# First layer of a graph network: first keys loaded ahead of the weights, one tile counted in the prologue turn, transposes moved within a turn

## What was changed

The load of the first keys is issued ahead of the weights, and the weights ahead of the second keys. The first tile is counted in the prologue turn, ahead of VectorE's wait for the weights; TensorE and ScalarE wait for the weights in turn 0 and no longer ahead of the prologue turn. In every turn the node rows of the next pair are copied at the turn's start, and transposed and copied in its middle, where they had been handled at its end.

```diff
--- before.py
+++ after.py
@@ -1057,13 +1057,17 @@
 
             @block.sync
             def _(s):
+                def weights():
+                    for to, of in loads:
+                        s.dma_start(to, of).then_inc(s_w, 16)
+
                 for to, of in bias:
                     s.dma_start(to, of).then_inc(s_row, 16)
-                for to, of in loads:
-                    s.dma_start(to, of).then_inc(s_w, 16)
 
                 def body(it):
                     for i in range(2):
+                        if i == 1 and first(it):
+                            weights()
                         if not isinstance(it, int):
                             s.wait_ge(s_cnt, (it * 2 + i - 1) * HT)
                         s.dma_start(keyb[:, i, :], g.keyrow.rearrange("k e -> (k e)")[
@@ -1072,8 +1076,6 @@
 
             @block.scalar
             def _(s):
-                s.wait_ge(s_w, 16 * len(loads))
-
                 def roots(it, dve, name, act, i):
                     for j in J:
                         dve.wait(s, it, name, j)
@@ -1096,7 +1098,12 @@
                         ins.then_inc(act.sem, 1)
 
                 def body(x, a, b, c, d):
+                    if x is not None:
+                        for j in J:
+                            s.activation(xs[:, j, :], g.xflat[:, bass.ds((x * 2 + j) * F, F)], ACT.Copy).then_inc(act_x.sem, 1)
                     if a is not None:
+                        if first(a):
+                            s.wait_ge(s_w, 16 * len(loads))
                         roots(a, dve_a, "var1", act_a, 0)
                     if d is not None:
                         for j in J:
@@ -1106,12 +1113,14 @@
                         normal(a, dve_a, "nm1", act_a, 0)
                     if c is not None:
                         affine(c, pe_c, "h2T", act_c, 1)
+                    if d is not None:
+                        for j in J:
+                            s.activation(g.xflat[:, bass.ds((d * 2 + j) * F, F)], y[:, j, :], ACT.Copy).then_inc(act_d.sem, 1)
                     if x is not None:
                         for j in J:
-                            s.activation(xs[:, j, :], g.xflat[:, bass.ds((x * 2 + j) * F, F)], ACT.Copy).then_inc(act_x.sem, 1)
+                            pe_x.wait(s, x, "xT", j)
+                            s.activation(xT[:, j, :], big[0][j][:, 0:P], ACT.Copy).then_inc(act_x.sem, 1)
                     if d is not None:
-                        for j in J:
-                            s.activation(g.xflat[:, bass.ds((d * 2 + j) * F, F)], y[:, j, :], ACT.Copy).then_inc(act_d.sem, 1)
                         for j in J:
                             pe_d.wait(s, d, "x12", j)
                             s.activation(g.yflat[:, bass.ds((d * 2 + j) * F, F)], small[j][:, 0:F], ACT.Copy)
@@ -1120,10 +1129,6 @@
                     if b is not None:
                         roots(b, dve_b, "var2", act_b, 1)
                         normal(b, dve_b, "nm2", act_b, 1)
-                    if x is not None:
-                        for j in J:
-                            pe_x.wait(s, x, "xT", j)
-                            s.activation(xT[:, j, :], big[0][j][:, 0:P], ACT.Copy).then_inc(act_x.sem, 1)
                     if c is not None:
                         roots(c, dve_c, "vary", act_c, 2)
                     if a is not None:
@@ -1132,9 +1137,6 @@
 
             @block.tensor
             def _(t):
-                t.wait_ge(s_w, 16 * len(loads))
-                t.wait_ge(s_row, 16 * len(bias) + ROWS)
-
                 def transposed(it, act, name, of, pe):
                     for j in J:
                         act.wait(t, it, name, j)
@@ -1154,6 +1156,9 @@
 
                 def body(x, a, b, c, d):
                     if a is not None:
+                        if first(a):
+                            t.wait_ge(s_w, 16 * len(loads))
+                            t.wait_ge(s_row, 16 * len(bias) + ROWS - 1)
                         for j in J:
                             act_x.wait(t, a, "xT", j)
                             t.matmul(big[0][j][:, :], one3[:, :], pieces[:, row1], start=True, stop=False)
@@ -1171,6 +1176,8 @@
                     if b is not None:
                         second(b, 0)
                     if d is not None:
+                        if first(d):
+                            t.wait_ge(s_row, 16 * len(bias) + ROWS)
                         for j in J:
                             act_d.wait(t, d, "yT", j)
                             t.matmul(small[j][:, 0:F], yT[:, j, :], w12[:, 0, :], start=True, stop=False)
@@ -1178,6 +1185,12 @@
                             t.matmul(small[j][:, 0:F], yT[:, j, :], neg2[:, :], start=False, stop=True)
                             t.matmul(small[j][:, F:2 * F], yT[:, j, :], w12[:, 1, :], start=True, stop=True
                                      ).then_inc(pe_d.sem, 1)
+                    if x is not None:
+                        for j in J:
+                            act_x.wait(t, x, "xs", j)
+                            if a is not None:
+                                act_a.wait(t, a, "n1", j)
+                            t.transpose(big[0][j][:, 0:P], xs[:, j, :], g.ident[:, :]).then_inc(pe_x.sem, 1)
                     if b is not None:
                         second(b, 1)
                     if c is not None:
@@ -1190,12 +1203,6 @@
                                 ins = t.matmul(small[j][:, 0:F], hT[1][:, j, k * P:(k + 1) * P], wcls[:, k, :],
                                                start=False, stop=k == KD - 1)
                             ins.then_inc(pe_c.sem, 1)
-                    if x is not None:
-                        for j in J:
-                            act_x.wait(t, x, "xs", j)
-                            if a is not None:
-                                act_a.wait(t, a, "n1", j)
-                            t.transpose(big[0][j][:, 0:P], xs[:, j, :], g.ident[:, :]).then_inc(pe_x.sem, 1)
                     if a is not None:
                         if c is not None:
                             act_c.wait(t, c, "h2T", 1)
@@ -1223,20 +1230,20 @@
                     row(v.scalar_tensor_tensor(out=pieces[:, :], in0=part[:, i, :], scalar=g.ident[0:3, i:i + 1],
                                                in1=pieces[:, :], op0=ALU.mult, op1=ALU.add))
                 row(v.memset(eps[:, :], EPS))
-                v.wait_ge(s_w, 16 * len(loads))
-                row(v.tensor_scalar(neg2[:, :], w12[:, 1, :], -1.0, None, ALU.mult))
-                assert done[0] == 16 * len(bias) + ROWS
-
                 def body(x, a, b, c, d):
                     ch = {n: Chain(v, s_chain[n], 0 if it is None else it, LINKS[n])
                           for n, it in zip("xabc", (x, a, b, c))}
-                    counted = [0]
+                    counted = [HT if first(a) else 0]
 
                     def count(n):
 
-                        if a is None:
-                            return
-                        for c in range(counted[0], counted[0] + n):
+                        if a is not None:
+                            n = min(n, 2 * HT - counted[0])
+                            counted_of(a, range(counted[0], counted[0] + n))
+                            counted[0] += n
+
+                    def counted_of(a, which):
+                        for c in which:
                             i, k = divmod(c, HT)
                             tile = (a * 2 + i) * HT + k
                             if k == 0:
@@ -1256,7 +1263,6 @@
                                 v.tensor_tensor(move[:, :], move[:, :], g.other[:, at], ALU.bitwise_and).then_inc(s_cv, 1)
                                 v.wait_ge(s_cv, (a * 2 + i) * 4 + 3)
                                 v.tensor_tensor(g.place[:, at], g.place[:, at], move[:, :], ALU.bitwise_xor).then_inc(s_cv, 1)
-                        counted[0] += n
 
                     def stats(ch, dve, j, i, x):
 
@@ -1286,6 +1292,11 @@
                         for j in J:
                             v.scalar_tensor_tensor(out=agg[:, j, :], in0=low[:, j, :], scalar=-HALFBIG, in1=low[:, j, :],
                                                    op0=ALU.is_gt, op1=ALU.mult).then_inc(dve_x.sem, 1)
+                        if first(x):
+                            counted_of(x, range(HT))
+                            v.wait_ge(s_w, 16 * len(loads))
+                            row(v.tensor_scalar(neg2[:, :], w12[:, 1, :], -1.0, None, ALU.mult))
+                            assert done[0] == 16 * len(bias) + ROWS
                     count(9)
                     if b is not None:
                         pe_b.wait(v, b, "h2", 0)
```

## What the kernel has to compute

```python
def _graph_conv(x, src, dst, ew, W_rel, b_rel, W_root):
    msg = x[src] * ew[:, None]
    agg = jax.ops.segment_max(msg, dst, num_segments=N)
    agg = jnp.where(jnp.isfinite(agg), agg, 0.0)
    return agg @ W_rel.T + b_rel + x @ W_root.T
...
h = _graph_conv(x, src, dst, ew, Wrel1, brel1, Wroot1)
h = jax.nn.relu(_layernorm(h, g1, b1))
h = _graph_conv(h, src, dst, ew, Wrel2, brel2, Wroot2)
h = jax.nn.relu(_layernorm(h, g2, b2))
return h @ Wcls.T + bcls
```

## The kernel as it stood

| what | value |
| --- | --- |
| time, median of 3 runs | 5126.43 us (5126.01 to 5128.35) |
| the profiled execution | 5127.16 us, span 5125.2 us |
| VectorE (DVE) busy in the span | 3333.7 us, 65% |
| TensorE (PE) busy in the span | 3778.5 us, 74% |
| GpSimd (POOL) busy in the span | 2911.9 us, 57% |
| first engine work of the first layer | 1407.38 us (issue of the bias loads) |
| counting on VectorE | 850 columns, from 1428.2 us to 2056.3 us |

### One profiled run, no edit

How to read it: one execution, slowest core, us unless ns; L and a number is a source line. 1 busy time by engine, 2 the same in 40 slices (tenths; PEclk the granted TensorE clock), 3 DMA queues, 4 the chain that set the end, 5 groups by cost and what they waited for, 6 DMA issues and landing times. The chain is left out here.

```text
span 5125.2 us, 87712 instructions
## 1 busy us (share of the span) xinstructions
PE 3778.5 (74%) x18006; PEld 2578.7 (50%) x18007; DVE 3333.7 (65%) x9875; ACT 1447.6 (28%) x3473; POOL 2911.9 (57%) x2917
## 2 busy tenths in 40 slices
PE   0377777777678888599779988998988983555563
PEld 0266666666534444355446655555555552444441
DVE  5688888888788888423232244554544446788878
ACT  0255555555444444100000022222222221000012
POOL 1477777777457777777600017777777770333334
PEclk9856656565688888699989985555555555999996
DMA  5577777777433332399666636666666663655530
GB/s 103 146 251 246 251 249 252 250 250 249 160 123 97 97 97 88 77 200 201 136 193 203 203 105 173 176 179 172 178 174 176 177 158 73 163 143 142 143 102 25
DMA packets 1057653, 843.57 MB, mean 165 GB/s; under 512 B 546808, under 2 KB 952812, under 8 KB 1044022
## 3 DMA queue, kind: packets, MB, share of 16 engines
q1 hardware_dynamic: 785634, 597.46, 38.9%
q0 software_dynamic: 98096, 176.73, 13.5%
q10 hardware_dynamic: 173844, 68.53, 5.5%
HBM read 601.34 MB, written 167.28 MB: 150 GB/s over the span
## 5 line engine op out<-in xcount | busy, mean ns | idle before, releaser
L2302 POOL DMA_INDIRECT ring<-xl_rows,idx x896 | 896.4, 1000 | 788.5 <-DVE idx L2381 513.8
L413 POOL DMA_INDIRECT ringa<-x_sign_pos,idxa x880 | 865.0, 983 | 302.1 <-issue 296.0
L965 POOL DMA_INDIRECT edge_counts<-edge_cnt,places x832 | 820.7, 986 | 360.9 <-issue 272.0
L2374 PE MATMUL zps<-We,eaT 64*128 64x128 f32 x1792 | 710.8, 498 | 0.0
L2648 PE MATMUL ops<-val,hot 128*128 128x200 f32 x1792 | 369.7, 351 | 273.8 <-DVE out L2667 244.5
L2372 PE MATMUL zps<-xr,hotT 128*128 x2688 | 454.1, 301 | 149.8 <-ACT hotT L2354 76.6
L2404 DVE TENSOR_TENSOR z<-zps,ring 128x512 f32<-128x512 f32 x224 | 154.9, 691 | 607.8 <-PE zps L2374 505.5
L2374 PEld LDWEIGHTS zps<-We,eaT 64*128 64x128 f32 x1792 | 447.4, 309 | 163.6 <-issue 145.9
L2615 POOL TENSOR_TENSOR val<-rows,val 128x512 f32<-128x512 f32 x224 | 234.4, 1047 | 508.4 <-ACT val L2634 488.4
L498 PE MATMUL sela<-hota,endsa 128*128 128x128 f32 x1760 | 392.7, 393 | 132.3 <-ACT endsa L439 118.2
L2648 PEld LDWEIGHTS ops<-val,hot 128*128 128x128 f32 x1792 | 301.9, 193 | 341.5 <-DVE out L2667 307.8
(11 more groups left out here) (365 smaller groups left out, 5971.9 us busy)
## 6 DMA issues: line engine op xcount, KB each, us to landing
edge_counts<-zeroa SPq DMA_DIRECT2D x55, 1568.0 KB
matd<-edge_counts SPq DMA_DIRECT2D x12, 6272.0 KB
keyb<-edge_keys SPq DMA_DIRECT2D x50, 1216.0 KB
dstb<-dst_in_tile SPq DMA_DIRECT2D x112, 512.0 KB
xl_of_steps<-ring SPq DMA_DIRECT2D x224, 256.0 KB
rows<-xl_of_steps SPq DMA_DIRECT2D x224, 256.0 KB
reseta<-resets SPq DMA_DIRECT2D x110, 512.0 KB
dstba<-dst_in_tile_bf ACTq DMA_DIRECT2D x112, 256.0 KB
```

The costliest lines, as they stand in the source:

```text
L413: p.indirect_dma_start(out=ring[:, k, :], out_offset=None, in_=table, in_offset=bass.IndirectOffsetOnAxis(ap=idx[:, k:k + 1], axis=0)).the ...
L965: p.indirect_dma_start(out=g.M.rearrange("d s -> (d s)").unsqueeze(1), out_offset=bass.IndirectOffsetOnAxis(ap=g.place[:, c:c + 1], axis=0 ...
L2302: p.indirect_dma_start(out=ring[:, c, k, :], out_offset=None, in_=g.xl_rows[0:N, :], in_offset=bass.IndirectOffsetOnAxis(ap=idx[:, q * GS ...
L2374: ins = t.matmul(zk, eaT[:, c, k, :], g.We[:, :], start=False, stop=True)
```

## On the chip

The kernel needs nearly the same time, 0.3% less.

The changed kernel takes 5112.79 us (median of 8 runs, 5106.57 to 5116.84) against 5128.12 us (8 runs, 5126.01 to 5134.94): a ratio of 0.997, 95% interval 0.9959 to 0.998, that is 10.3 to 21.0 us less. The profiled execution has a span of 5110.7 us.

The account below looks back on a forecast made before the run. GpSimd's chain of 832 indirect stores was taken to set the end, so its first store's start counts: 1420.7 + 7.85 + 0.82 = 1429.4 us, 8.8 us earlier, with nothing for the moved transposes. Predicted 5117.6 us, range 5114 to 5122.

Parts of the forecast that it names:

- GpSimd and not VectorE sets the end.: First layer and next stage: GpSimd's 832 indirect stores run through to 2537.0 us; VectorE, though busy, does not set the end.
- 13 us of that room: Room at the layer's end: gone if moved transposes make VectorE wait beyond 0.5 us in each of 25 turns.
- All 17 counts of the first tile run in the prologue turn, and the keys are there by then.: Prologue turn: 17 counts right behind the aggregates, keys asked for ahead of the weights; first store at 1429.4 us.
- a first store 22.0 us after the first load: First layer's start: first store at 1429.4 us, from 1420.7 + 7.85 + 0.82, instead of 1438.2 us.
- GpSimd does not wait again.: After the first store: batches of 16 stores last about 21 us, VectorE counts a tile in some 12.5 us, so no wait.
- The moved transposes bring nothing.: Middle of a turn: moved transposes and copies lie on engines with 22 us of room at the end; given nothing.
- "8.8 us earlier", and both stages move by the whole 8.8 us.: First store at 1429.4 us, 8.8 us earlier; the first layer and the next stage both move by that.
- the range given: Whole kernel's time: 5114 to 5122 us around a predicted 5117.6 us.
- The 512 stores of the layer were taken to last the same.: First layer's stores: batches of 16 last about 21 us, and both stages should move by the whole 8.8 us.

## Afterwards

### Why the prediction was wrong in size and right in kind

The main cause of the measured outcome is that GpSimd's chain of 832 indirect stores, which ends both the first layer and the stage behind it, starts earlier. The changed kernel takes 5112.79 us against 5128.12 us. Held back until the second tile is counted, so that the first store comes 33.4 us after the layer's first load and no longer 21.6 us, it takes 5127.27 us, as much as the kernel before measured beside it (5127.15 us), with everything else of the change in place. The counts in the prologue turn with the key load ahead of the weights, without the moved transposes, keep the gain: 5114.08 us.

- *GpSimd and not VectorE sets the end.* Right. VectorE hardly waits in the turns of either kernel (8.9 and 10.1 us of 620), and the layer's other engines end 21.8 us ahead of GpSimd's last store before and 19.2 us after. The forecast left 13 us of that room; 19.2 us are left, as the other engines moved up by 9.9 us as well. In the changed kernel with the store held back they end 5 us earlier than in the kernel before, and that bought nothing.
- *All 17 counts of the first tile run in the prologue turn, and the keys are there by then.* Right: the counts start 11.5 us after the key load's issue, with no wait. Forecast was a first store 22.0 us after the first load; it came after 21.57, 21.65 and 21.66 us in three traces.
- *GpSimd does not wait again.* Right: 0.9 us of waits for VectorE after the first.
- *The moved transposes bring nothing.* Right: alone they took 5126.18 us, a ratio of 1.0002 (0.9993 to 1.0011). They do what they say. TensorE's wait for the copy of the transposed rows, in the kernel before between 1440 and 2060 us, is gone in the changed kernel between 1430 and 2050 us; in its place stands one for VectorE's normalised rows (76.8 us with the transposes moved alone). The waits of the kernel before, then of the changed kernel (us, times, longest):

```profile
PE bigb L1159 <- ACT xTb L1126: 92.5, 23, 9.5
```

```profile
PE smallb L1171 <- DVE yb L1325: 77.9, 23, 6.7
```

  TensorE still waits, at another row, and now for VectorE.
- *"8.8 us earlier", and both stages move by the whole 8.8 us.* This is the step that failed, a term of the sum that was too small. The measured gain is 15.3 us by the medians, with an interval of 10.3 to 21.0 us, and the time lies 1.2 us below the range given. (Against the 5126.43 us that the forecast started from, a median of 3 runs, it is 13.6 us.) Two things were missing.
  - The old time from the first load to the first store was read from one trace, 30.8 us. It was the shortest of four with the old order (the kernel before, the same with the transposes moved alone, and the kernel before twice on another chip): 30.8, 32.4, 33.8 and 31.9 us, on average 32.2 us. The old first store stood behind the weights, the first products and their statistics, and both scattered: in two of the four VectorE waited for the weights (0.59 and 1.75 us), and from the first product to the second tile's statistics it took 6.4 us in the one trace that was read and 7.2 to 7.7 us in the other three, where TensorE's granted clock rose from 0.50 to 1.00 later. With the counts ahead of all that, three traces agree within 0.1 us. Against 21.6 us the average gain is 10.6 us; with the two traces from the other chip left out it is 10.0 us.
  - The 512 stores of the layer were taken to last the same. From the first of them to the next stage it is 678.2 to 681.8 us in the five traces with a late first store, and 677.0 to 677.4 us in the three with an early one. The mean of the four with the old order is 679.5 us, so 2.3 us more. That the stretch follows the start of the chain and nothing else of the change is seen with the store held back, 678.7 us.

  Together 12.9 us (11.3 us without the other chip), inside the intervals of both measurements of the change (15.3 us, 10.3 to 21.0, and 14.2 us, 9.2 to 21.0). The 1 to 4 us up to these medians are not traced to a place. Eight traces of this kernel and its variants were taken; in the six of them that are not from that chip, code that all share takes 1405.6 to 1408.8 us ahead of the layer and 2583.0 to 2588.2 us behind the start of the last store, so single traces cannot tell such a remainder from scatter.

### What to carry to other kernels

Where one engine runs a long chain of work of its own, at its own pace, through two stages, look for what stands ahead of its first instruction: work of a few us there, moved into the time in which another engine waits for its first loads, is worth its full length at the end, while an earlier end of the other engines was worth nothing here. A start that hangs on a dozen loads and on the first products of an engine that stood idle scatters from run to run, here by 3 us; one trace of it is one draw, and a range for the gain has to allow for that.

### What the runs showed of the hardware

GpSimd's stores follow each other every 1.27 us (median), but four times in the 512 there is a pause: in all eight traces behind the 113th store and then every 112 stores, which is every seven batches. In the next stage the count starts anew: its two pauses stand behind its 113th and its 225th store and last 6.0 to 6.6 us. (A pause is given as the distance between the starts of the two stores around it.) How long a pause of the first layer is goes with the key load beside it. Two of the pauses, from the timelines of the kernel before and then of the changed kernel:

```profile
1877.21 0.33 SPq L1069 DMA_DIRECT2D keyb<-edge_keys  x1
1877.86 0.97 POOL L965 DMA_INDIRECT edge_counts<-edge_cnt,places  x1 [0.32 <-issue]
1883.34 1.13 POOL L965 DMA_INDIRECT edge_counts<-edge_cnt,places  x1 [4.51 <-issue]
```

```profile
1867.94 0.96 POOL L965 DMA_INDIRECT edge_counts<-edge_cnt,places  x1 [0.30 <-issue]
1870.60 1.14 POOL L965 DMA_INDIRECT edge_counts<-edge_cnt,places  x1 [1.69 <-issue]
1871.08 0.33 SPq L1073 DMA_DIRECT2D keyb<-edge_keys  x1
```

In the first a key load of 1216 KB was issued 0.65 us ahead of the store, and the two stores are 5.48 us apart; in the second the next key load came only after the pause, and they are 2.66 us apart. The four pauses sum to 15.1 us in the kernel before (4.30, 2.67, 5.48, 2.66) and to 13.0 us in the changed kernel (2.66, 4.79, 2.66, 2.85): moving the chain against VectorE's turns, which set when keys are loaded, changed how many of the pauses are long, two before and one after. A load issued just ahead does not always lengthen a pause: the last one of the changed kernel takes 2.85 us with a load issued 0.21 us ahead of its store. The two other traces with the counts ahead have the same pattern, 12.8 and 12.7 us, the two more traces of the kernel before 15.0 and 15.8 us; with the transposes alone it is 13.3 us, with the store held back 14.1 us. On average it is 14.8 us in the four traces with the old order and 12.8 us in the three with an early store: 2.0 of the 2.3 us in the stretch of the stores. It is read from traces; no run took the key loads away.

What a pause itself is stays open. The Trainium skill says on the page "Runtime: NRT & Kernel Launch", section "Instruction fetch mechanics", that an engine's instructions are fetched in blocks of 16 KiB while it runs on, mostly hidden. The trace agrees on the size for one of its two instruction queues: between 1440 and 2080 us this one moved 4 packets, 0.07 MB in all, in either kernel, and the other 12 packets, 0.10 MB in all, some 8 KB each. But none of these packets starts in one of the four pauses, so the traces do not show that the pauses are such fetches.
